# All five step lists of a two-layer graph kernel in another order, and two loads as steps of their own

### Which function is being tuned?

```python
h = jnp.maximum(_layernorm(x, axis=-1), 0.0)               # x (128, 64, 768), fp32
for l in range(2):
    m_left  = jnp.einsum('bsh,oh->bso', h, W_left[l])
    m_right = jnp.einsum('bsh,oh->bso', h, W_right[l])
    u_left  = jnp.einsum('bih,bjh->bij', h, m_left) / temper
    u_right = jnp.einsum('bih,bjh->bij', h, m_right) / temper
    u = u_left * adj_tri + u_left * diag_mask + u_right * jnp.swapaxes(adj_tri, 1, 2)
    delta_exp_u = jnp.exp(u) * adj
    attention = delta_exp_u / (jnp.sum(delta_exp_u, axis=2, keepdims=True) + 1e-10)
    h_lin = jnp.einsum('bsh,oh->bso', h, W_lin[l]) + b_lin[l]
    h = jax.nn.relu(_layer_norm(jnp.matmul(attention, h_lin), ln_a[l], ln_b[l]))
return x + h
```

### What does the change do?

The loads of tiles 0 and 1 of the second group, until now SyncE's part of the steps P.0 and P.1, become steps XF.0 and XF.1, placed in the first list as XF.1, then XF.0; their waits stay. All five lists have another order (the first is shown whole; the other four, of the same words, are cut). The sharing of low parts between VectorE and GpSimd is another.

```diff
@@ -48,7 +48,7 @@
 
 WARM_UP = (9, 2)
 
-LOW_ON_VECTOR = ((3, 4, 5, 6, 7, 8, 9, 10, 11,), (0, 2, 4, 5, 9, 10,), (2, 3, 6, 7, 8,), (0, 1, 4, 7, 8, 10, 11,))
+LOW_ON_VECTOR = ((1, 5, 6, 7, 8, 9, 10, 11,), (1, 2, 8, 11,), (2, 3, 5, 6, 7, 9, 11,), (0, 1, 3, 5, 7,))
 
 H_SLOTS = (0, 1, 2, 0)
 TURNS = 4
@@ -90,59 +90,60 @@
 
 
 FIRST_STEPS = """
-    V.0 X.0.1 X.1.1 VD.2 N.0.1 N.1.1 VS.0 X.2.1 N.2.1 V.1 X.3.1 N.3.1 P.0 P.1 P.2 VD.3 V.2 VD.4 M.0.0.2 VS.1 VS.2 X.0.2
-    P.3 M.1.0.2 V.3 X.1.2 VS.3 M.0.2.4 M.1.2.4 VD.5 V.4 VD.6 WL.0 WB.0 V.5 A VS.4 WT.0 WBL.0 VS.5 WA.0 SA.0 SA.1
-    M.2.0.4 M.3.0.4 S.0 WL.1 V.6 VS.6 WC.0 VD.7 WL.2 N.0.2 XL.2.2 SL.0 WCL.0 VD.8 R.1 R.0 WB.1 WT.1 SY.0 WBL.1 M.4.0.4
-    M.5.0.4 V.7 N.1.2 XL.3.2 VS.7 WA.1 VS.8 WCL.1 R.2 SX.0 VD.9 V.8 R.3 S.1 WC.1 M.6.0.4 WT.2 VD.10 V.9 M.7.0.4 VS.9
-    VS.10 V.10 WB.2 X.2.2 S.2 M.8.0.4 SY.1 VD.11 S.3 X.3.2 VD.12 N.2.2 V.11 WBL.2 RL.1 VS.13 VS.11 M.9.0.4 V.12 VD.13
-    VS.12 VD.14 SL.1 N.3.2 WA.2 WCL.2 WC.2 M.10.0.4 V.13 M.11.0.4 RL.0 RL.3 S.4 V.14 SX.1 VS.14 VL VD.16 RL.2 VD.15
+    X.0.1 X.1.1 N.0.1 V.0 VD.2 N.1.1 V.1 VS.0 XF.1 X.2.1 N.2.1 X.3.1 N.3.1 VS.1 XF.0 P.0 P.1 VS.2 VD.3 WL.0 V.2 WL.1
+    P.2 P.3 VS.3 A VD.4 WL.2 V.3 M.0.0.2 M.0.2.4 M.1.0.2 V.4 VD.5 X.0.2 X.1.2 M.1.2.4 WB.0 WT.0 N.0.2 WBL.0 WA.0 VD.6
+    M.2.0.4 VS.5 VS.4 SA.0 V.5 WC.0 VD.7 WCL.0 R.1 R.0 S.0 M.3.0.4 M.4.0.4 VS.6 SA.1 WT.1 WBL.1 WA.1 VS.7 V.6 VD.8 WB.1
+    V.7 SY.0 M.5.0.4 WCL.1 VS.8 S.1 WC.1 R.3 VD.9 R.2 V.8 M.6.0.4 S.2 SX.0 XL.2.2 N.1.2 WT.2 SL.0 M.7.0.4 VD.10 VS.9
+    V.9 M.8.0.4 VD.11 WB.2 X.2.2 XL.3.2 VS.10 V.10 M.9.0.4 VD.12 V.11 N.2.2 WC.2 WBL.2 WA.2 VS.11 VS.12 V.12 WCL.2 RL.1
+    X.3.2 S.3 M.10.0.4 VD.13 SY.1 VD.14 N.3.2 RL.0 S.4 RL.2 VS.13 M.11.0.4 VL V.13 V.14 SX.1 VD.15 VD.16 SL.1 RL.3
+    VS.14
 """
...
@@ -591,7 +592,7 @@
                         X = N + 1 if t < 2 else G + step[2]
                         sp.wait_ge(n_stored[t % 2], norm_count(N, 2 + t) if t < 2 else norm_count(X, t - 2))
                         load_rows(X, t)
-                    if kind == "P" and step[1] < 2:
+                    if kind == "XF":
 
                         sp.wait_ge(c_full, 2 * step[1] + 2)
                         load_rows(1, step[1])
```

More of the change, by code:

```diff
@@ L99 @@
+    V.9 M.8.0.4 VD.11 WB.2 X.2.2 XL.3.2 VS.10 V.10 M.9.0.4 VD.12 V.11 N.2.2 WC.2 WBL.2 WA.2 VS.11 VS.12 V.12 WCL.2 RL.1
+    X.3.2 S.3 M.10.0.4 VD.13 SY.1 VD.14 N.3.2 RL.0 S.4 RL.2 VS.13 M.11.0.4 VL V.13 V.14 SX.1 VD.15 VD.16 SL.1 RL.3
+    VS.14
 """
 PLAIN_STEPS = """
-    TX.1.1 SA.0 HK.0.5 UC.0 UC.1 U.0 U.1 HP.0.2 HA.0.d+b HP.0.5 VX.1 HK.0.1 TX.0.1 EX HA.0.c+b S.5 HP.0.1 EM HP.1.2
-    HK.1.1 HA.1.d+b HP.0.3 HK.0.6 HA.0.t+b HP.1.1 T.0 HP.0.6 SA.1 VX.2 HL.0.22 HH.0.12 TX.3.1 HP.1.4 TL.0 HL.0.11
@@ L105 @@
[L105 to L109, removed]
@@ L110 @@
-    SL.1 VD.12 V.11 VS.13 S.2 M.8.0.4 VD.13 M.9.0.4 FA.3 V.12 VD.14 S.3 V.13 M.10.0.4 M.11.0.4 S.4 VD.15 VS.14 V.14
-    VD.16
+    adj VX.1 UC.0 HP.0.2 HP.0.5 HK.0.5 HP.1.2 S.5 HP.0.1 U.0 U.1 UC.1 HK.0.1 HK.0.6 HA.0.d+b EX TX.1.1 EP SA.0 SA.1
+    HP.0.3 VS.3 VS.4 HA.0.c+b EM TX.0.1 T.0 HA.0.t+b TX.2.1 TL.0 HK.1.1 HP.1.1 HH.0.22 HL.0.22 HA.1.d+b T.2 TL.2
+    HH.0.11 ET SL.0 HP.0.6 HL.0.11 HK.1.5 HH.0.12 HK.1.6 HL.0.12 T.1 TX.3.1 HH.1.11 HP.1.4 HP.0.7 TL.1 TL.3 CP.0 HP.1.5
+    HP.1.6 HP.0.4 HP.1.3 T.3 HK.1.4 VS.5 HH.1.22 VX.2 VS.6 HA.1.t+b HL.1.11 C.0 HA.1.c+b HP.1.7 HH.1.12 HH.0.21 HL.0.21
@@ L112 @@
+    HH.1.21 HA.1.e+b HL.1.12 M.0.0.4 SY.0 HL.1.22 HL.1.21 V.3 V.4 SX.0 M.1.0.4 C.1 SY.1 SX.1 VX.3 VD.5 CE.0 CE.1
+    M.2.0.4 VD.6 V.5 V.6 A M.3.0.4 F.0 RL.0 VD.7 V.7 VD.8 VD.9 S.0 CP.1 M.4.0.4 M.5.0.4 F.1 V.8 VS.7 VS.8 VD.10 V.9 S.1
+    VS.9 M.6.0.4 FA.0 SL.1 VD.11 C.2 V.10 CE.2 M.7.0.4 VS.10 FA.1 VD.12 VS.11 CP.2 RL.1 V.11 VD.13 F.2 S.2 M.8.0.4
+    M.9.0.4 V.12 VD.14 C.3 VS.12 V.13 FA.2 FA.3 CE.3 F.3 RL.3 S.3 M.10.0.4 CP.3 M.11.0.4 VS.14 VD.15 V.14 VS.13 S.4
+    RL.2 VD.16
 """
 CHANGE_STEPS = """
-    TX.1.1 TX.0.1 UC.0 UC.1 HP.0.5 HK.0.5 HK.0.1 T.0 S.5 HK.0.6 HP.0.1 U.0 U.1 HA.0.d+b HA.0.c+b WL.0 EX EP EM TX.3.1
@@ L117 @@
[L117 to L121, removed]
@@ L122 @@
-    S.0 M.4.0.4 VD.8 FA.1 CE.2 VS.5 S.1 M.5.0.4 VS.7 WCL.1 VS.8 V.7 WC.1 WA.1 RL.1 VD.9 F.2 CP.2 V.8 VD.10 M.6.0.4 CE.3
-    VS.9 CP.3 V.9 VD.11 S.2 C.3 V.10 M.7.0.4 M.8.0.4 V.11 F.3 VS.10 S.3 WB.2 RL.2 WT.2 VD.12 WBL.2 FA.2 VD.13 RL.3
-    M.9.0.4 M.10.0.4 VS.11 VS.12 V.12 WCL.2 WC.2 VD.14 FA.3 M.11.0.4 V.13 A V.14 VS.13 VD.15 WA.2 S.4 VX.3 VS.14
+    UC.0 TX.0.1 HK.0.5 TX.1.1 SA.0 SL.0 HP.0.5 S.5 SA.1 UC.1 HP.0.1 HK.0.1 HK.0.6 U.0 U.1 EX HA.0.d+b EP EM WL.0 TX.3.1
+    HH.0.11 HP.0.2 HA.0.c+b HP.0.3 HA.0.t+b T.0 HH.0.22 HL.0.22 HH.0.12 T.3 SL.1 WL.1 TL.0 HP.0.6 TL.3 HK.1.1 HP.1.4 ET
@@ new lines @@
+    T.1 HP.0.7 HP.1.1 HK.1.4 TL.1 HK.1.5 T.2 VX.3 HP.0.4 VX.2 HL.0.11 HP.1.2 HL.0.12 TX.2.1 TL.2 SY.0 HH.1.11 HA.1.d+b
+    HL.1.11 HK.1.6 HA.1.c+b HP.1.5 HP.1.6 HP.1.3 HL.0.21 HA.1.t+b HA.1.e+b C.0 HP.1.7 SX.0 HL.1.22 HL.1.12 HL.1.21 CE.0
+    HH.0.21 HH.1.22 HH.1.12 HH.1.21 CP.0 V.3 VS.3 CE.1 CP.1 M.0.0.4 SY.1 SX.1 C.1 M.1.0.4 V.4 C.2 VD.5 VS.4 WT.0 F.0
+    S.0 F.1 adj WBL.0 FA.0 WA.0 M.2.0.4 WB.0 V.5 M.3.0.4 WA.1 VD.6 WT.1 RL.0 FA.1 VS.5 WC.0 WCL.0 WBL.1 WB.1 VD.7 V.6
+    VS.6 M.4.0.4 S.1 VD.8 CE.2 M.5.0.4 V.7 VS.7 WC.1 WCL.1 VX.1 VD.9 V.8 CE.3 VS.8 M.6.0.4 VD.10 V.9 VS.9 C.3 A S.2
@@ L125 @@
+    CP.2 CP.3 WL.2 M.7.0.4 VS.10 FA.2 F.2 F.3 V.10 M.8.0.4 WT.2 VD.11 WBL.2 WB.2 M.9.0.4 VD.12 WA.2 FA.3 V.11 VD.13
+    VS.11 VS.12 S.3 RL.2 WCL.2 V.12 M.10.0.4 S.4 WC.2 RL.3 VD.14 M.11.0.4 VS.13 V.13 VD.15 V.14 VS.14 RL.1
 """
 NEXT_STEPS = """
-    V.12 FA.3 HP.0.5 SA.0 UC.0 UC.1 S.5 U.0 U.1 VD.14 EM VD.15 HK.0.1 TX.0.1 HP.0.2 HP.1.2 HA.0.d+b HK.0.5 EX HK.0.6
-    TX.3.1 SL.0 FA.0 adj HK.1.1 HP.0.1 VX.1 VX.2 EP HH.0.11 HP.1.1 HA.0.c+b HA.1.d+b VX.3 V.14 TX.2.1 HL.0.11 HH.0.12
-    VD.4 VD.13 HL.0.12 VS.3 HA.0.t+b T.0 T.3 HL.0.22 HP.0.6 HP.1.4 HH.0.22 ET TX.1.1 VS.13 HK.1.6 T.2 TL.3 HP.0.3
@@ L132 @@
[L132 to L136, removed]
+    HP.0.2 S.5 UC.0 UC.1 HK.0.1 TX.0.1 HK.0.5 U.0 U.1 HA.0.d+b HK.0.6 VX.1 SA.0 HH.0.11 EX SL.0 T.0 TX.2.1 VS.12 HP.1.2
@@ new lines @@
+    T.2 TX.3.1 HH.0.22 adj HA.0.t+b VS.14 VD.13 HK.1.1 EP VS.4 FA.1 V.13 HP.0.5 EM HL.0.22 HP.0.1 HK.1.5 HP.1.1 CP.0
+    TL.2 VD.16 SA.1 RES.0 VD.14 HA.1.d+b HH.1.11 HA.0.c+b HL.1.11 HP.0.6 HP.0.3 TX.1.1 VX.2 HL.0.11 HL.0.12 HH.0.12
+    HP.0.7 T.3 ET HP.1.4 TL.3 CP.1 HP.1.5 HP.1.6 TL.0 TL.1 HP.0.4 FA.2 VX.3 HA.1.t+b HL.0.21 HA.1.c+b VD.4 HA.1.e+b
+    HL.1.22 VS.6 HK.1.6 T.1 VS.8 VS.9 VS.10 CP.2 HP.1.3 SY.0 HH.0.21 HH.1.22 HK.1.4 HH.1.12 C.0 SX.0 HP.1.7 RES.1 V.3
+    VD.15 M.0.0.4 VS.3 HL.1.12 HL.1.21 CE.0 FA.3 HH.1.21 M.1.0.4 VS.11 VD.5 CE.1 V.4 V.5 M.2.0.4 C.1 VD.12 VS.5 M.3.0.4
@@ L137 @@
+    V.12 VD.6 V.6 CP.3 FA.0 F.0 C.2 V.14 S.0 VD.7 VD.8 M.4.0.4 F.1 M.5.0.4 V.7 VS.7 V.8 VD.9 A VD.10 V.9 S.1 CE.2
+    M.6.0.4 M.7.0.4 VS.13 VD.11 CE.3 V.10 V.11 SY.1 C.3 S.2 M.8.0.4 M.9.0.4 F.2 F.3 S.3 SL.1 M.10.0.4 M.11.0.4 SX.1 S.4
 """
 LAST_STEPS = """
-    UC.0 HP.0.2 S.5 U.0 U.1 HA.0.d+b UC.1 EM HP.0.5 HP.0.1 HL.0.11 HP.1.1 HK.0.5 HA.0.c+b HP.0.6 HL.0.12 HK.0.1
-    HA.0.t+b HL.0.22 RES.2 HH.0.11 HK.0.6 FA.1 HP.0.3 EX CP.0 CP.1 EP HH.0.12 HP.0.7 HK.1.1 RES.3 HH.0.22 HP.1.2 HP.0.4
-    FA.3 ET HA.1.d+b HL.0.21 HH.0.21 HH.1.11 CE.0 HK.1.5 CE.1 HK.1.6 C.0 C.1 HL.1.11 F.0 HP.1.5 HP.1.6 HP.1.3 FN.0 F.1
@@ L144 @@
-    HP.1.7 HP.1.4 HA.1.c+b HL.1.12 HH.1.12 HH.1.22 HA.1.t+b HL.1.22 C.2 HL.1.21 FN.1 CP.2 CP.3 FA.2 HH.1.21 CE.2 CE.3
-    FA.0 F.2 FR.0 FR.1 C.3 F.3
+    RES.3 HP.0.2 U.0 U.1 UC.0 UC.1 HK.0.1 HK.0.5 HH.0.11 RES.2 EX HA.0.d+b FA.0 EM HK.0.6 HL.0.11 S.5 HP.0.1 HA.0.c+b
+    HL.0.12 HK.1.1 EP HH.0.12 HA.0.t+b HH.0.22 HP.0.5 HP.1.1 HL.0.22 ET HH.0.21 HL.0.21 HP.0.6 HA.1.d+b FA.1 HH.1.11
+    CE.0 CP.0 CP.1 CE.1 HK.1.5 HP.0.3 HL.1.11 HK.1.6 HP.0.7 HP.0.4 FA.2 FN.0 FN.1 HH.1.12 F.0 F.1 HA.1.c+b HP.1.2 FA.3
@@ L146 @@
+    C.0 C.1 HL.1.12 HP.1.5 CP.2 HP.1.6 HP.1.3 HP.1.7 HP.1.4 C.2 HA.1.t+b HH.1.22 HL.1.22 HL.1.21 HH.1.21 CE.2 CE.3 F.2
+    FR.0 FR.1 F.3 CP.3 C.3
 """
```

### What did one profiled run look like?

One profiled execution on the slowest core, in us unless ns is written; L12 is line 12 of the kernel. 1 busy time (PEld: TensorE's weight loads), 2 busy tenths in 40 slices (PEclk: granted clock), 3 DMA queues, 4 the chain that ended last, 5 costly groups with the idle time before them and its releaser, 6 DMA issues.

```text
span 373.5 us, 5011 instructions; the slowest of 8 cores (366.3 to 373.5 us)
## 1 busy us (share of the span) xinstructions
PE 342.5 (92%) x1727; PEld 298.5 (80%) x1727; DVE 284.2 (76%) x521; ACT 168.7 (45%) x276; POOL 148.8 (40%) x126
## 2 busy tenths in 40 slices
PE   4499899999999999999999899999999999999950
PEld 1397688788888888899988688879988888899940
DVE  2478898977787779348899798767876994667787
ACT  2644484463743244344744363364752232253650
POOL 3530136542075632550596663241064633030181
PEclk9699899999999999999999989999999999999995
DMA  7798976497631348957046988578524535050024
GB/s 180 190 176 150 141 137 209 136 201 148 109 86 43 86 126 169 225 117 109 3 63 107 154 166 176 82 207 148 109 46 151 158 112 170 0 171 14 0 84 170
DMA packets 127608, 46.99 MB, mean 126 GB/s; under 512 B 85536, under 2 KB 122912, under 8 KB 127360
## 3 DMA queue, kind: packets, MB, share of 16 engines
q1 hardware_dynamic: 90128, 28.45, 36.5%
q10 hardware_dynamic: 37456, 18.22, 20.3%
HBM read 35.95 MB, written 8.13 MB: 118 GB/s over the span
## 4 chain that ended last, share of the span: by engine, by line
PE 55%; DVE 12%; DMA 10%; ACT 7%; POOL 6%; issue 5%; SPq 3%; ACTq 1%; DVEq 0%
PE pm L804 28%; PE pu L935 10%; PE pm L935 7%; DMA side<-in_L_gnn_W_left_dram 6%; POOL wr L746 4%; ACT wr L1038 2%; PE pm L823 2%; PE pu L897 2%; DMA side<-in_L_gnn_W_right_dram 2%; PE pc L957 2%; DVE wr L1146 2%; SPq L524 2%; DMA rows<-in_L_gnn_W_lin_dram 2%; PE pc L935 2%; DVE wl L1146 2%
## 5 line engine op out<-in xcount | busy, mean ns | idle before, releaser
L804 PE MATMUL pm<-ht,wr 128*128 128x512 f32 x828 | 197.3, 396 | 4.5 <-DVE gt L1146 2.5
L804 PEld LDWEIGHTS pm<-ht,wr 128*128 128x128 f32 x828 | 156.1, 191 | 38.7 <-DVE gt L1146 4.6
L715 POOL TENSOR_TENSOR rows<-rows 128x384 f32<-128x384 f32 x44 | 49.9, 1152 | 94.7 <-DVE ht L1146 55.0
L1146 DVE TENSOR_TENSOR gt<-pm,gt 128x512 fp32r<-128x512 f32 x48 | 32.7, 684 | 30.9 <-ACT gt L1047 30.8
L1038 ACT CAST wr<-side 128x768 fp32r<-128x768 f32 x40 | 33.3, 833 | 42.5 <-DMA side<-in_L_gnn_W_left_dram 18.1
L746 POOL TENSOR_TENSOR wr<-side,wr 128x768 fp32r<-128x768 f32 x18 | 34.0, 1892 | 43.6 <-ACT wr L1038 43.6
L1047 ACT CAST gt<-pm 128x512 fp32r<-128x512 f32 x48 | 28.0, 582 | 45.8 <-PE pm L804 37.3
L765 POOL TENSOR_TENSOR hs<-rows,hs 128x768 fp32r<-128x768 f32 x16 | 31.7, 2003 | 16.8 <-ACT hs L1006 16.6
L1146 DVE TENSOR_TENSOR wr<-side,wr 128x768 fp32r<-128x768 f32 x22 | 25.5, 1160 | 6.8 <-ACT wr L1038 6.8
L935 PE MATMUL pm<-wl,hs 128*128 128x384 f32 x144 | 27.8, 339 | 0.8 <-DVE wl L1146 0.7
L735 POOL TENSOR_TENSOR col<-col,powers 128x1 f32<-128x1 f32 x16 | 12.3, 771 | 38.8 <-DVE col L1342 20.5
(11 more groups left out here) (134 smaller groups left out, 447.6 us busy)
## 6 DMA issues: line engine op xcount, KB each, us to landing
side<-in_L_gnn_W_left_dram ACTq DMA_DIRECT2D x19, 384.0 KB, 5.1
side<-in_L_gnn_W_right_dram ACTq DMA_DIRECT2D x19, 384.0 KB, 5.3
side<-in_x_dram SPq DMA_DIRECT2D x13, 384.0 KB, 3.6
h_dram<-side SPq DMA_DIRECT2D x12, 384.0 KB, 4.3
rows<-h_dram SPq DMA_DIRECT2D x48, 96.0 KB, 4.7
rows<-in_L_gnn_W_lin_dram SPq DMA_DIRECT2D x40, 96.0 KB, 5.3
rows<-in_L_gnn_W_right_dram ACTq DMA_DIRECT2D x4, 384.0 KB, 3.7
out_dram<-side SPq DMA_DIRECT2D x4, 384.0 KB, 2.6
```

The costliest lines, as they stand in the source:

```text
L715: return nc.gpsimd.tensor_tensor(dst, a, b, op).then_inc(made, 1)
L804: last = nc.tensor.matmul(pm[:, k % M_BANKS, t0 * P:t1 * P], wr[:, k % RING, a, kc, :], ht[:, kc, t0:t1, b, :], start=(kc == 0 and n == 0) ...
L1146: return nc.vector.tensor_tensor(dst, src, hi.bitcast(F32), ALU.subtract)
```

### How fast was the old version?

| | |
|---|---|
| median of 3 runs | 374.22 us (373.15 to 374.38) |
| profiled execution, time | 375.27 us |
| its span, slowest core (1) | 373.5 us (cores 366.3 to 373.5) |
| TensorE busy | 342.5 us, 92% |
| VectorE busy | 284.2 us, 76% |
| ScalarE busy | 168.7 us, 45% |
| GpSimd busy | 148.8 us, 40% |
| DMA | 46.99 MB, mean 126 GB/s |

### What was predicted before the run?

The prediction took TensorE to bound the kernel almost throughout, so only its holes could be won back: 374.2 - 1.0 (head) - 3.0 (linear weights) = 370.2 us, range 366.0 to 374.5, with a chance of 0.68 for faster.

### Faster or slower?

New time over old: 1.0123, so slower.

The changed kernel took 379.01 us (median of 5 runs, 376.88 to 380.68) against 373.51 us for the kernel before (5 runs, 373.15 to 374.38): a ratio of 1.0123, 95% interval 1.0083 to 1.0162. It is slower, by 1.2%. In part of the runs of this study one die or both showed a lower granted clock and all times were longer, so ratios and comparisons of times leave those runs out, and where a profile had such cores only its other cores are averaged here.

What follows compares the result with a forecast made beforehand.

Steps and rivals of the forecast that it cites:

- The head: Start of the first list: tile 0 normalised ahead of a load waiting for GpSimd, tile 1 still behind it; 0.97 us won.
- The linear weights: First list: loads ahead of the adjacency store, second pair some ten microseconds earlier; 3 us of 4.1 us expected back.
- That what is won in the first list is kept: Assumed in the sum: the 1.0 and 3.0 us won come off the total in full.
- The other lists: Lists after the first: one visible hole of 3.3 us at 200 to 220 us; nothing counted as gained or lost.
- the hole that the forecast saw and left at zero: TensorE at 200 to 220 us: 82 matmuls where a full stretch holds 98, 3.3 us; no gain or loss counted.
- The two loads as steps of their own: The two new steps XF in the first list: they only swap the loads of tiles 0 and 1; no time counted.
- The other side: Earlier linear weights crowd the side loads, late lists open holes of some 3 us: 377 us; chance of slower 0.18.

### Why was the prediction wrong?

Forecast was 370.2 us, faster; measured was a ratio of 1.0123, slower by 4.6 us. The main cause is shown: the lists of passes 1 to 3, whose effect the forecast put at zero, each open waits on TensorE, which had no slack there. With one low-part step of pass 1 moved to a later place and the lists and the sharing of passes 2 and 3 put back, and the new first list kept, the kernel took 374.27 us beside 374.14 us for the kernel before. Its ratio of 1.0033 has an interval (0.9989 to 1.0077) that holds 1 and lies below that of the new kernel (1.0083 to 1.0162): most of the loss is gone, and whether all of it is stays open.

- **The head (forecast: tile 0 is normalised ahead of a load that waits for GpSimd, tile 1 still behind it, 1.0 us won): right.** The first transposes start at 10.1 us instead of 13.8 us, those of tile 1 at 14.3 instead of 15.1 us (medians), and M.2 starts 1.1 us sooner, 27.65 against 28.77 us.
- **The linear weights (forecast: with their loads ahead of the adjacency store the second pair starts some ten microseconds earlier, VectorE need not stand at the weights, 3 us won): wrong.** The store kept SyncE for little: in the kernel before, the issues of the first pair alone lasted until 28.73 us on the slowest core and the store was let go at 30.83 us; on the eight cores 2.0 to 6.0 us passed between the two pairs. With the sixteen loads of two pairs ahead of it, SyncE spent 20.82 us issuing them on the slowest core, and the first load of the second pair was issued at 26.9 to 29.7 us on the eight cores against 31.2 to 31.6 us, 2 to 4 us sooner. VectorE then waited for the second pair on no core (before: on five), but longer for the first, which the store never held: 2.40 us of waits per core for both pairs together, against 2.66 us. The transposes of the two pairs began on average at 32.5 and 46.6 us against 32.7 and 46.4 us, no sooner. On the slowest core VectorE stood 4.1 us at the first pair, with the low part of M.2 queued behind, and TensorE waited 3.6 us ahead of M.4. On the mean of the cores the first list's projections won 0.85 us here, and 0.78 to 2.87 us in the three other profiles with this first list, in which the transposes began at most 1.4 us sooner; what decides between these values is not traced.
- **That what is won in the first list is kept (assumed in the sum): wrong.** The products of pass 0 that follow took 1.73 us longer. With the new first list alone the projections ended 2.87 us sooner than before and those products lasted 4.23 us longer: the low part of M.11, which the score step S.5 needs, came late on every core (2.5 us), its cast behind a normalisation on ScalarE and its low part behind a side weight's on VectorE. In the new kernel, with its own list of pass 0, that wait is 0.97 us.
- **The other lists (forecast: nothing gained or lost): wrong, and this decides the sign.** The projections of pass 1 lost 1.67 us, the products of pass 2 1.55 us and the last pass 1.24 us, all on the mean of eight cores. In pass 1 the hole that the forecast saw and left at zero did go (1.4 us on the mean, at S.1 and M.5), but a larger one opened: the new order has VectorE make the low part of side weight 3, 2.53 us long, and then normalise a context tile ahead of the low parts of M.0 and M.1; S.0 waits 2.35 us for M.1. With that one low part moved behind M.1 the excess of the three steps from C.2 to M.2 fell from 4.25 to 0.65 us and the kernel took 376.15 us, a ratio to before of 1.0064 (1.0025 to 1.0103). The rival reading, that S.0 merely stands too early, fell: with S.0 moved behind M.3, M.2 waited 1.7 us for M.0. In pass 2 the exponential and the mask of the attention stand behind other work on ScalarE and VectorE, and the context C.0 waits 1.46 us; in the last pass no other product stands between HP.0.7 and HP.0.4 to cover the wait of HP.0.4 for a sum, 1.40 us. With those steps moved forward these two waits fell to 0.20 and 0.13 us, but the two stretches won only 1.4 us together, as part of each wait came up at the next step.
- **The two loads as steps of their own (forecast: nothing): nothing seen.** They are issued at 16.25 us against 15.63 us on the slowest cores, and the linear weights behind them at 17.12 against 17.30 us.
- **The other side (377 us, by holes of some 3 us in the late lists and by crowded loads): half of it was what came.** The holes in the late lists came, and were larger, 4.46 us. That crowded loads delay the side weights was not seen: no wait of 1 us or more of TensorE on the slowest core ends at a side weight.

What stays open: how much the small waits of the products of pass 0 cost the slowest core one by one, what the new sharing of low parts does by itself, and whether pass 1 could keep all that its mended order wins.

### What carries over to other kernels?

Where one engine is busy nearly all the time, a new order must be read at each step that frees it: list what stands ahead of that step on each in-order engine. Here one operation that was not urgent, put ahead of two evictions, cost the main engine 3.6 us, more than its own length of 2.53 us. A gain in one stage counts only if the inputs of the steps behind it come sooner too: here 2.9 us won in one stage were lost again in the next. Before loads are moved ahead of a wait on one queue, look at how long the queue is busy up to that wait: here the wait held it for only 2 to 6 us more, and the wait at the use moved to the loads in front. When cores differ by several microseconds in a stretch, a gain of one microsecond there needs more than one profile.

### What did the runs show of the hardware that was not expected?

- The same low part of a side weight on VectorE (128 x 768) took 2.53 us while GpSimd ran two subtractions of 128 x 768 (4.42 us), and 0.95 us when it ran after them beside small GpSimd operations. The Trainium skill, SBUF — State Buffer, section "SBUF: two separate sides", says that a VectorE operation with two SBUF inputs and a GpSimd operation that reads SBUF lock each other out of a shared pair of ports for the whole instruction. The rows agree with that.
- After TensorE's wait of 2.35 us in pass 1 the eight matmuls of S.0 on the slowest core took 2.07 us instead of 1.24, and the granted clock was 0.89 of the full 2.4 GHz from 200 to 204 us and 0.69, a mean between the two levels of 1.2 and 2.4 GHz, from 204 to 208 us; it was 1.00 again from 208 us. All eight cores had the same wait there, but the clock fell on six of them only: over the four microseconds from the start of S.0 it was 0.57 to 0.65 on these and 1.00 on cores 3 and 7. From the start of S.0 to the start of M.3 the six took 6.5 to 6.8 us and the two 5.2 us. The hole so cost six cores 1.3 to 1.6 us more than its wait. With the wait cut to 0.34 us the clock stayed at 1.00 on all eight.
- SyncE's single issues of 96 KB loads took 0.66 to 3.76 us on the slowest core when many stood in a row, with the DMA engines 0.72 to 1.01 busy from 10 to 30 us. The Trainium skill, Perfetto Trace Analysis, section 'What "DMA-bound" means', counts an issuing engine that is solid with DMA slices as a limit of its own. The 20.82 us on SyncE agree with that; as the DMA engines were busy too, no run here shows which of the two set the pace.
